# A four-layer conditioned transformer on eight cores: three norms applied to centred rows, layer 1 reordered, and an opening with one-column condition products

**Profile.** How to read it: one execution, slowest core, us unless ns; L and a number is a source line. 1 busy time by engine, 2 the same in 40 slices (tenths; PEclk the granted TensorE clock), 3 DMA queues, 4 the chain that set the end, 5 groups by cost and what they waited for, 6 DMA issues and landing times.

```text
span 64.5 us, 1372 instructions; the slowest of 8 cores (63.8 to 64.5 us)
## 1 busy us (share of the span) xinstructions
PE 57.8 (90%) x545; PEld 44.0 (68%) x548; DVE 26.6 (41%) x78; ACT 31.6 (49%) x75; POOL 9.3 (14%) x32
## 2 busy tenths in 40 slices
PE   5997799999899969997998999999979999998950
PEld 1316565978689958944855598899666495876940
DVE  0032679205662364554327990331017960114520
ACT  2556061941961805702745096097585077950610
POOL 3317000200000344036810000000020000030000
DMA  0958189899998000000000000000000000000001
GB/s 0 100 117 222 35 178 176 205 292 277 304 314 313 22 0 0 0 10 5 0 0 0 5 0 0 10 0 0 0 0 0 0 0 10 0 0 0 0 0 41
DMA packets 2342, 4.25 MB, mean 66 GB/s; under 512 B 416, under 2 KB 1184, under 8 KB 2336
## 3 DMA queue, kind: packets, MB, share of 16 engines
q1 hardware_dynamic: 2160, 4.14, 25.3%
q10 hardware_dynamic: 144, 0.03, 0.2%
q0 software_dynamic: 32, 0.00, 0.0%
HBM read 4.10 MB, written 0.07 MB: 65 GB/s over the span
## 4 chain that ended last, share of the span: by engine, by line
PE 52%; issue 19%; DVE 9%; DMA 6%; POOL 6%; ACT 2%; POOLq 1%; SPq 1%; DVEq 0%
PE psum L614 50%; DMA w<-weights 6%; DVE hT L495 3%; POOL rstd L278 3%; PE psum L632 2%; DVE xhat L475 1%; DVE k_round L517 1%; DVE bn L462 1%; POOLq L89 1%; POOL mod_a L321 1%; ACT square L374 1%; SPq L258 1%; POOL mod_a L291 1%; ACT std L382 0%; DVE y L587 0%
## 5 line engine op out<-in xcount | busy, mean ns | idle before, releaser
L278 POOL TENSOR_TENSOR rstd<-base,minus_half 128x1 f32<-128x1 f32 x6 | 3.4, 558 | 39.7 <-DVE base L457 24.4
L614 PE MATMUL psum<-const-bfloat16-1.0 128*128 128x512 bf16 x21 | 7.4, 485 | 0.8 <-PEq L956 0.8
L526 DVE TENSOR_REDUCE neg_max<-psum 128x4 fp32r<-128x512 f32 x12 | 7.5, 684 | 0.7 <-PE psum L614 0.5
L614 PEld LDWEIGHTS psum<-ident_r,neg_max 128*128 128x128 f32 x48 | 5.8, 189 | 2.3 <-DVE neg_max L526 1.5
L614 PE MATMUL psum<-ident_r,neg_max 128*128 128x128 f32 x48 | 6.3, 281 | 0.0
L361 ACT ACTIVATE probsT<-psum 128x512 f32<-128x512 f32 x8 | 4.1, 602 | 3.7 <-PE psum L614 3.7
L614 PE MATMUL psum<-hT,w 128*128 128x128 f32 x34 | 5.0, 287 | 1.0 <-DVE hT L495 0.9
L614 PEld LDWEIGHTS psum<-hT,w 128*128 128x128 f32 x34 | 4.2, 191 | 2.1 <-DVE hT L495 2.1
L614 PE MATMUL psum<-vec,const 128*128 128x128 f32 x34 | 5.2, 277 | 0.0
L377 ACT ACTIVATE x<-psum 128x128 f32<-128x128 f32 x7 | 1.9, 275 | 6.7 <-DVE bn L462 5.5
L614 PEld LDWEIGHTS psum<-const-bfloat16-1.0 128*128 128x128 bf16 x24 | 2.8, 120 | 3.1 <-issue 2.7
(11 more groups left out here) (130 smaller groups left out, 101.9 us busy)
## 6 DMA issues: line engine op xcount, KB each, us to landing
w<-weights SPq DMA_DIRECT2D x3, 512.0 KB, 9.3
w<-weights SPq DMA_DIRECT2D x3, 256.0 KB, 5.8
w<-weights SPq DMA_DIRECT2D x2, 384.0 KB, 9.3
w<-weights SPq DMA_DIRECT2D x1, 320.0 KB, 4.0
w<-weights SPq DMA_DIRECT2D x1, 192.0 KB, 4.8
const<-constants SPq DMA_DIRECT2D x1, 136.0 KB, 3.2
w<-weights SPq DMA_DIRECT2D x1, 128.0 KB, 4.0
const<-constants SPq DMA_DIRECT2D x1, 68.0 KB, 3.8
```

The source lines that it names most:

```text
L278: nc.gpsimd.tensor_tensor(rstd[:, :], base[:, :], minus_half[:, :], ALU.pow).then_inc(rstd_ready, 1)
L526: nc.vector.tensor_reduce(neg_max[:, g * NI:(g + 1) * NI], bank(g, BANK).rearrange("p (i k) -> p i k", i=NI), AX.X, ALU.max, negate=True). ...
L614: return nc.tensor.matmul(out, lhsT, rhs, start=start, stop=stop)
```

**Timings so far.**

| | before |
|---|---|
| time, median of 3 runs | 66.15 us (66.06 to 66.23) |
| the profiled execution, its own time | 66.26 us |
| its span on the slowest core (core 2) | 64.5 us (the eight cores: 63.8 to 64.5) |
| granted TensorE clock, all cores | 1.000 |
| busy: PE, PE weight loads | 57.8 us (90%), 44.0 us (68%) |
| busy: VectorE, ScalarE, GpSimd | 26.6 us (41%), 31.6 us (49%), 9.3 us (14%) |
| chain that ended last, by engine | PE 52%, issue 19%, DVE 9%, DMA 6%, POOL 6%, ACT 2% |
| moved by DMA | 4.25 MB |

**Computes.**

```python
# layer 0: adaptive norm from silu(c), grouped-query attention (16 heads of 8), gated MLP with exact gelu
h = _ln(x) * (1.0 + sc1) + sh1
x = x + g1 * _gqa_attn(h, wq, wk, wv, wo)
h = _ln(x) * (1.0 + sc2) + sh2
x = x + g2 * _mlp(h, w1, b1, w2, b2)
# layer 1: linear attention (softmax of q over a head's features, of k over tokens), gated by c itself
q = jax.nn.softmax(q, axis=-1)
k = jax.nn.softmax(k, axis=1)
ctx = jnp.einsum('bnhd,bnhl->bhdl', k, v)
y = jnp.einsum('bnhd,bhdl->bnhl', q, ctx).reshape(B, T, D)
h = layer_norm(y, sn_g, sn_b) * (1.0 + scale) + shift
x = x + gate_msa * (jax.nn.silu(h) @ out_W + out_b)
# layer 2: modulated layer norms, full attention, MLP with exact gelu
# layer 3: root-mean-square norms with a clipped scale, masked attention, MLP silu(x1) * x2
```

**Modification.** Norms: the roots of 1a and 2a move from GpSimd to ScalarE. 2a, 2m and 3a no longer wait for xhat: the centred rows (for 3a the plain ones) are turned while the root is made, VectorE scales the turned rows by mod_a to xa, TensorE spreads the root over the partitions by a second transpose, and hT is the product of the two. The folded weights are gone. The biases and shift products of layer 2 move into layer 1. For 2m, four one-column products and one addition make the bias columns.

Layer 0 and 1: the bias and residual products of layer 0's MLP run ahead of hT, the table of the logarithm and exponential is loaded ahead of the copy of x, fewer bias products stand ahead of the turn of 1a, the maxima of k enter as a broadcast operand instead of a diagonal matrix, the spread of the maxima of q moves to GpSimd, the copy of v to VectorE, and the bias of q into the exponential; the fill-ins of layers 1 and 2 are gone.

Opening: the two condition products are one column wide instead of 128, gate0a moves from the second weight piece to the third, and ten fill-ins stand ahead instead of nine.

```diff
 LOADS = [
-    (("shift0a", D), ("scale0a", D)),
-    (("k0", D), ("q0", D), ("v0", D), ("gate0a", D)),
-    (("gate0m", D), ("shift0m", D), ("scale0m", D)),
+    (("scale0a", D), ("shift0a", D)),
+    (("k0", D), ("q0", D), ("v0", D)),
+    (("gate0a", D), ("gate0m", D), ("shift0m", D), ("scale0m", D)),
...
-ACT_ROOTS = ("0m", "2m")
+ACT_ROOTS = ("0m", "1a", "2a", "2m")
 GATED = (5, 6, 7, 0)
-FOLDED = [("2a", 3 * D), ("2m", F), ("3a", 3 * D)]
+SPREAD = ("2a", "2m", "3a")
+TURNED = {"2a": (2, 0), "2m": (7, 6), "3a": (6, 3)}
 ATTENTIONS = (0, 2, 3)
+Q_BANK = {0: 4, 2: 3, 3: 4}
...
-IDLE = {("norm", 0, "a"): 0, ("norm", 0, "m"): 0, ("norm", 1, "a"): 0, ("norm", 1, "s"): 4, ("norm", 2, "a"): 0,
-        ("norm", 2, "m"): 0, ("norm", 3, "a"): 0, ("norm", 3, "m"): 3, ("modulate", 0, "a"): 2,
-        ("modulate", 1, "s"): 2, ("modulate", 2, "a"): 2, ("modulate", 2, "m"): 1,
-        ("modulate", 3, "m"): 0, "context": 1, "start": 9}
+IDLE = {("norm", 3, "m"): 3, ("modulate", 0, "a"): 2, "start": 10}
...
             wait_weights(pool, "o0")
             nc.gpsimd.tensor_tensor(w_out0[:, :], wcol("o0"), gate_a[:, :], ALU.mult).then_inc(w_out0_ready, 1)
-            root("1a")
+            pool.wait_ge(max_q_ready, 1)
+            nc.gpsimd.tensor_copy(neg_max_wide[:, :, :], neg_max_q[:, :, :].broadcast_to([T, H, HD])).then_inc(max_q_spread, 1)
...
                 act.wait_ge(q_done, a + 1)
-                scaled_q(q_round[:, :]).then_inc(q_round_ready, 1)
+                nc.scalar.activation(q_round[:, :], bank(Q_BANK[layer]), ACT.Copy, scale=SCALE).then_inc(q_round_ready, 1)
...
             copy_x("out", 0, "0m")
+            root("0m")
             table("gelu_and_others")
             gelu(0)
+            table("natural_log_exp_and_others")
             copy_x("down", 0, "1a")
-            table("natural_log_exp_and_others")
-
-
-            act.wait_ge(lin_done, 3)
-            nc.scalar.activation(v_lin[:, :], bank(5), ACT.Copy).then_inc(lin_copied, 1)
+            root("1a")
...
+            nc.scalar.activation(hs[:, :], bank(0), ACT.Silu, scale=mod_a[:, n:n + 1], bias=mod_b[:, n:n + 1]).then_inc(hs_ready, 1)
+            table("natural_log_exp_and_others")
+            root("2a")
             copy_x("out", 1, "2a")
-            table("natural_log_exp_and_others")
-            copy_turned("2a")
...
+            def statistics(which, src):
+
+                nc.vector.bn_stats(bn[:, :], src).then_inc(stats_read, 1)
+                dve.wait_ge(stats_read, norm_no(which))
+                if which in ACT_ROOTS:
+                    nc.vector.bn_aggr(mv[:, :], bn[:, :]).then_inc(var_ready, 1)
+                else:
+                    link(nc.vector.bn_aggr(mv[:, :], bn[:, :]))
+                    nc.vector.tensor_scalar(base[:, :], mv[:, 1:2], EPS, None, ALU.add).then_inc(var_ready, 1)
+
+            def squares_base(which):
+
+                dve.wait_ge(sum_sq_ready, ("3a", "3m").index(which) + 1)
+                nc.vector.tensor_scalar(base[:, :], sum_sq[:, :], D * EPS3 * EPS3, None, ALU.max).then_inc(var_ready, 1)
...
+            def centre(which, src):
+
+                dve.wait_ge(var_ready, norm_no(which))
+                nc.vector.tensor_scalar(xhat[:, :], src, mv[:, 0:1], None, ALU.subtract).then_inc(xhat_ready, 1)
 
             def modulate(which):
+                n = NORMS.index(which)
+                if which in SPREAD:
+                    dve.wait_ge(mod_ready, mod_no(which))
+                    dve.wait_ge(centred, SPREAD.index(which) + 1)
+                    link(nc.vector.tensor_scalar(xa[:, :], bank(TURNED[which][0]), mod_a[:, n:n + 1], None, ALU.mult), (turned, norm_no(which)))
+                    nc.vector.tensor_tensor(hT[:, :], bank(TURNED[which][1]), xa[:, :], ALU.mult).then_inc(hT_ready, 1)
+                    return
...
-            def fold(which, first):
-
-                wait_weights(dve, first)
-                dve.wait_ge(mod_ready, mod_no(which))
-                n, cols = NORMS.index(which), MCOL[which]
-                at = WCOL[first].start
-                nc.vector.tensor_scalar(w_mod[:, cols], w[:, at:at + cols.stop - cols.start], mod_a[:, n:n + 1], None, ALU.mult)\
-                    .then_inc(folded_ready, 1)
...
             def modulation(which, b, done):
 
+                n = NORMS.index(which)
                 dve.wait_ge(cond_done, done)
-                n = NORMS.index(which)
-                nc.vector.tensor_tensor(mod_b[:, n:n + 1], bank(b, 1, 0), vcol(f"bshift{which}"), ALU.add)
-                return nc.vector.tensor_scalar(mod_a[:, n:n + 1], bank(b, 1, D), vcol(f"bscale{which}"), 1.0, ALU.add, ALU.add)
+                nc.vector.tensor_scalar(mod_a[:, n:n + 1], bank(b, 1), vcol(f"bscale{which}"), 1.0, ALU.add, ALU.add)
+                dve.wait_ge(cond_done, done + 1)
+                return nc.vector.tensor_tensor(mod_b[:, n:n + 1], bank(b + 1, 1), vcol(f"bshift{which}"), ALU.add)
...
+            nc.vector.tensor_reduce(neg_max_k[:, :], bank(0), AX.X, ALU.max, negate=True).then_inc(max_k_ready, 1)
+            dve.wait_ge(lin_done, 2)
+            nc.vector.tensor_reduce(neg_max_q[:, :, 0], bank(1).rearrange("p (h d) -> p h d", d=HD), AX.X, ALU.max, negate=True)\
+                .then_inc(max_q_ready, 1)
+            dve.wait_ge(lin_done, 3)
+            nc.vector.tensor_copy(v_lin[:, :], bank(5)).then_inc(v_lin_ready, 1)
...
+            statistics("1s", y[:, :])
+            dve.wait_ge(c_spread, 1)
+            wait_weights(dve, "o1")
+            nc.vector.tensor_tensor(w_out1[:, :], wcol("o1"), bank(2), ALU.mult).then_inc(w_out1_ready, 1)
+            dve.wait_ge(cond_done, 6)
+            conditions(bank(6, 4 * WIDE).rearrange("p (n t) -> p n t", t=WIDE)[:, :, 0], "bcond2m", 4, 4).then_inc(cnd_ready, 1)
+            normalise("1s", y[:, :])
+
+
+            dve.wait_ge(sum_done, sum_no("out", 1))
+            statistics("2a", bank(STREAM))
+            centre("2a", bank(STREAM))
+            dve.wait_ge(up2_cols_done, 1)
+            nc.vector.tensor_tensor(up2_cols[:, :], bank(1, FC), vec[:, VCOL["bup2"]], ALU.add).then_inc(up2_cols_ready, 1)
+            modulate("2a")
             attention(2)
-            normalise_sum("out", 2, "2m")
+            dve.wait_ge(sum_done, sum_no("out", 2))
+            statistics("2m", bank(STREAM))
+            dve.wait_ge(x_ready, sum_no("out", 2))
+            centre("2m", x[:, :])
             modulate("2m")
 
 
-            normalise_sum("down", 2, "3a")
+            squares_base("3a")
+            modulate("3a")
...
+            def centred_turn(which, src):
+
+                nc.tensor.transpose(bank(TURNED[which][0]), src, ident).then_inc(centred, 1)
+
+            def spread_root(which):
+
+                wait_root(pe, which)
+                nc.tensor.transpose(bank(TURNED[which][1]), rstd[:, :].broadcast_to([T, D]), ident).then_inc(turned, 1)
...
-                    pe.wait_ge(w_down0_ready, 1)
+                    pe.wait_ge(diag_down0_ready, 1)
...
+                which = f"{layer}a"
+                n = NORMS.index(which)
+                shift_b = (mod_b[:, n:n + 1] if layer == 2 else cnd[:, 7:8]).broadcast_to([D, T])
+                wk, wq, wv = (wcol(f"{name}{layer}") for name in "kqv")
+                if layer == 0:
+                    turn("0a", 3)
+                    keep_warm(IDLE["modulate", 0, "a"], 4)
+                elif layer == 2:
+                    mm(bank(6), shift_b, wv, start=False, stop=False)
+                    pe.wait_ge(mod_ready, mod_no("2m"))
+                    wait_weights(pe, "up2")
+                    for c in range(FC):
+                        if c == FC - 1:
+                            pe.wait_ge(xhat_ready, norm_no("2a"))
+                            centred_turn("2a", xhat[:, :])
+                        m = NORMS.index("2m")
+                        last = mm(bank(1, 1, c), wcol("up2", c), mod_b[:, m:m + 1])
+                    last.then_inc(up2_cols_done, 1)
+                    spread_root("2a")
+                else:
+                    pe.wait_ge(mod_ready, mod_no("3a"))
+                    wait_weights(pe, "q3")
+                    mm(bank(5), wk, shift_b, stop=False)
+                    mm(bank(7), wq, shift_b, stop=False)
                     pe.wait_ge(mask_ready, 1)
-                    masks(range(NR - 1))
-                if layer == 2:
-                    per_column(6, vcol("bv2"))
-                    per_feature(5, "bk2")
-                    per_feature(7, "bq2")
-                if layer:
-                    pe.wait_ge(x_ready, sum_no("out", 1) if layer == 2 else sum_no("down", 2))
-                if layer == 2:
-                    per_feature(4, "bq2")
-                if layer:
-
-                    which = f"{layer}a"
-                    n = NORMS.index(which)
-                    shift_b = mod_b[:, n:n + 1].broadcast_to([D, T])
-                    pe.wait_ge(mod_ready, mod_no(which))
```

(206 more changed lines are left out.)

89 lines of the change are left out of this document (29 added, 60 removed).

**Estimate beforehand.** The prediction took the relay between engines, not PE's 90% busy share, as the bound. Stage gains of 0.5 + 0.6 + 0.5 + 0.4 + 0.3 + 0.1 = 2.4 us gave 63.75, shaded to 63.9 us for PE queue order; range 63.0 to 65.0.

**After the run.** New time over old: 1.0285, so slower.

The changed kernel takes 68.12 us (median of 4 runs, 67.80 to 68.24) against 66.17 us for the kernel before (66.06 to 66.23). The ratio is 1.0285, with a 95% interval of 1.0241 to 1.0330: 2.9% slower, where 63.9 us was forecast.

A forecast was written before the change was run, and what follows sets the result against it.

The forecast's parts named there:

- the strongest way to slower: Opening: fewer products there, TensorE reaches its fast level later, attention 0's products at half speed some 3 us; 66.8 us, slower 0.03.
- Norm 1a and layer 0's MLP: Residual and bias products move ahead of hT, fewer stand before the turn, the later table load gives part back: 0.6 us.
- Layer 1: The diagonal leaves the chain, with the spread of q's maxima and a product ahead of them: 0.5 us.
- Norm 2a: ScalarE's root and the parallel turn save 0.4 us, less than the gap, as table load and bias columns' addition stand before.
- Norm 2m: Its root stays on ScalarE; a gain of 0.1 us.
- Norm 3a: xhat behind the root and a copy give way to one product: 0.3 us.
- The opening: One-column passes take about half of 1.02 us, and the smaller second weight piece arrives before hT: 0.5 us off.
- The tenth fill-in: In the opening: it ends about when the first weights land, at 5.12 us, and costs nothing.

**Why the prediction was wrong.**

**What set the time: TensorE's clock behind norm 2a.** The changed kernel drops the fill-ins of layers 1 and 2 and moves layer 2's bias and shift products ahead into layer 1. Between 29.0 and 31.5 us TensorE is then busy for 1.48 us, part of it with one-column products, and waits 0.8 us in one piece. On five of eight cores in the profiled execution the granted clock fell to half between 31.6 and 33.6 us, on each of them 0.6 to 1.1 us after the products of hT began, and on one of them for 10.2 us, which is nearly all of attention 2. That core took 66.3 us, and a core that kept the clock 62.2. With five fill-ins of 384 columns put into the wait, no core fell. Two of four runs then took 64.1 us (ratio to the kernel before 0.969) where the changed kernel took 68.1; the other two took 65.4, each with one core that was late from the opening on. With the opening of before in both, where no core was late, the same fill-ins took the time from 68.07 to 64.21 us. So the missing activity costs 3.9 to 4.0 us, twice what the rest of the change gains. Taking the nine fill-ins of layer 1 and norm 2a out of the kernel before, with no other edit, made seven of eight cores fall, between 28.6 and 30.5 us, and took 1.3% more.

**The step that failed.** The prediction counted only the relays and summed 2.4 us of gain. It read the fill-ins as work that nothing waits for, and did not ask what TensorE would still do between the sum of layer 1 and attention 2. The clock was named as the strongest way to slower, but for the opening: the products of attention 0 at half speed, 66.8 us, at 3%. The stage was wrong: with the opening of before in the changed kernel, the time stayed at 68.07 us. The profile before showed 1.000 on all cores, and that says the clock was held, not that it would be held with less work. The count that would have warned is in TensorE's rows: before, 16 passes of 128 columns and two fill-ins of 512 between the sum and hT; in the changed program, two wide passes, eight of one column and two transposes.

**The relays were sized well, norm 2m apart.** Core 5 kept its clock in both profiled executions. Starts in us:

| mark on core 5 | before | after | gained so far | in this stage |
|---|---|---|---|---|
| hT of norm 0a | 6.63 | 6.26 | 0.37 | 0.37 |
| att of layer 0 | 14.55 | 14.17 | 0.38 | 0.01 |
| hT of norm 1a | 22.77 | 21.80 | 0.97 | 0.59 |
| y of layer 1 | 27.17 | 25.53 | 1.64 | 0.67 |
| products of hT, norm 2a | 33.50 | 31.49 | 2.01 | 0.37 |
| att of layer 2 | 40.66 | 38.77 | 1.89 | -0.12 |
| hT of norm 2m | 43.43 | 41.55 | 1.88 | -0.01 |
| att of layer 3 | 55.74 | 53.55 | 2.19 | 0.31 |

- Norm 1a and layer 0's MLP: 0.6 forecast, 0.59 found. As forecast, the table load moved to the head of the relay.
- Layer 1: 0.5 forecast, 0.67 found, without the diagonal and with less ahead in TensorE's queue.
- Norm 2a: 0.4 forecast, 0.37 found; attention 2 gives 0.12 back.
- Norm 2m: 0.1 forecast, none found. The scaling to xa starts at 41.06 us and hT at 41.55, so the two passes over the turned rows take the place of the one subtraction and copy.
- Norm 3a: 0.3 forecast, 0.31 found.

The span of core 5 fell by 2.2 us (64.4 to 62.2), those of cores 0 and 6, which kept the clock too, by 1.7 and 2.0, and the kernel with the five fill-ins stands 2.0 us below the one before when no core is late.

**The opening.** 0.5 us was forecast; with the new opening alone the kernel took 65.94 us, 0.2 us less. Three steps of that term failed. One-column products were to take half the time of wide ones; the four passes took 0.58 us against 0.68 on cores at the fast level, and up to 0.99 against up to 1.18 on cores still at the slow one. The tenth fill-in was to cost nothing, since the first weights land at 5.12 us; but they land that late only on some cores. On core 0 the condition products began at 4.57 us before and at 4.99 us after, behind the tenth fill-in, and hT of the first norm came 0.33 us later. And hT was to find its weights: on core 4 hT is written from 5.89 us, and its products wait for the second weight piece and start at 6.74.

The fear about the opening was right in kind, for single cores. TensorE's timeline of core 5 and then of core 1, changed kernel:

```profile
4.98 0.85 PE L622 MATMUL psum<-sil,w 128*128 128x1 f32 x4
...
6.72 0.94 PE L622 MATMUL psum<-hT,w 128*128 128x128 f32 x6
```

```profile
5.09 0.99 PE L622 MATMUL psum<-sil,w 128*128 128x1 f32 x4
...
7.04 1.58 PE L622 MATMUL psum<-hT,w 128*128 128x128 f32 x6
```

Six passes of hT take 1.58 us on core 1 against 0.94 on core 5: core 1 is still at its first, slow level, and stays there until after 9.3 us, where two passes take 0.61 us against 0.39. From there on it is 1.5 to 2.2 us behind the other cores. Only three such executions were traced; in the others such a core can be told by its span, 1.3 us or more above the rest at the same mean clock. So read, it decided two of six runs of the kernel before with the new opening alone and two of four of the changed kernel with the fill-ins, and stood beside the falls, without deciding, in three of six of the changed kernel: seven of 16 with the new opening. With the wide products and nine fill-ins there is one in 29 (the kernel without its fill-ins left out), a run of the kernel before that took 67.44 us, with one core at 65.7. So it happens in both openings, and these counts say that it is more frequent in the new one. Which of its edits does that was not tried apart.

The Trainium skill, in "TensorE: Matmul & The Clock Gate", section "What's actually happening", says that the slow level is the default and that activity releases it, and that the point of the rise varies from run to run. The traces agree, and show a spread between the cores of one execution too: core 4 reached the fast level ahead of hT's products (0.91 us for six passes) and core 1 only after them. The Trainium skill, in the section "HAM oscillation — how this bites in real kernels" of the same page, tells of clocks lost in long waits for loads. Here the granted clock fell with no load awaited, with TensorE busy for 1.48 of 2.50 us and with no wait longer than 0.81 us in that stretch.

Two things stay open. Why one core falls for 3.4 us, another for 10.2 and a third not at all behind the same work was not isolated. In the profiled execution cores 2, 3 and 7 reached their fast level earliest and fell for the shorter time, core 4 came next and fell for the longer, cores 0, 5 and 6 reached it later and did not fall, and core 1 reached it last and fell for the shorter time again. And whether the one-column products or the 0.8 us wait weigh more was not tried apart.

**What to carry to other kernels.**

A fill-in or a bias product that nothing waits for may be what holds TensorE's clock. When a change shortens a relay, moves products ahead of it or makes them one column wide, count what TensorE still runs around it; five short fill-ins in the new wait cost 0.04 us at most here and returned 3.9 to 4.0. A granted clock of 1.000 before says nothing of the margin, and with eight cores one that falls is enough: look at the clock of every core, not at a mean.

**What was not expected of the hardware.**

- The clock fell on some cores and not on others with TensorE's work alike within 0.02 us: 1.48 us busy in 2.5 us on core 4 (fell to half at about 32.5 us) and on core 5 (did not). With 2.29 us busy in the same 2.5 us no core fell.
- The length of a fall sets most of its cost. From hT of norm 2a to att of layer 2, 10.2 us at half speed cost 4.1 us (11.7 against 7.6), and 3.4 us at half speed cost 1.1 (8.7 against 7.6) on each of four cores. The spans alone hide that: three of the four had started norm 2a's products 0.3 to 0.6 us ahead of core 5 and ended only 0.4 to 0.8 behind it.
- The row of the granted clock reads 1.00 in the first 5 us, although TensorE is at its slow level: the fill-ins of 512 columns start 0.43 us apart there, and later four of them take 1.03 us. A core that comes late to the fast level shows 1.000 for its mean clock; its matmuls' durations tell it, not its clock.
